# Attention with two stacks of 64 rows: the maxima's matmuls beside the scores', the values' matmuls between the halves

## The chip, the cores and the metric

The kernel runs on one core of one Trainium2 chip. The metric is the device time in microseconds (us) of one execution, the median of several. The core has five engines with queues of their own: TensorE (PE in the profile, with its weight loads as PEld), VectorE (DVE), ScalarE (ACT), GpSimd (POOL) and SyncE (SP, which here only issues DMAs). They wait for one another through semaphores.

## The reference

Two layers. Each is a cross-attention of x (8 batches, 256 rows, 128 channels) to a context (8 batches, 512 rows), followed by a mixture of 8 experts with two experts a token. Layer 0's attention is a difference of two softmaxes over the same values; layer 1's is a plain one with biases. There are 16 heads of 8 channels.

```python
# layer 0, attention
attn1 = jax.nn.softmax(jnp.einsum('bhqd,bhkd->bhqk', q1, k1) * SCALE, axis=-1)
attn2 = jax.nn.softmax(jnp.einsum('bhqd,bhkd->bhqk', q2, k2) * SCALE, axis=-1)
diff_attn = attn1 - lambda_full * attn2
x = jnp.einsum('bhqk,bhkd->bhqd', diff_attn, v1)
# then an RMS norm, the projection, a layer norm and the experts; layer 1 the same with one softmax
```

## The kernel before

The work of attention is cut into units: one batch with one of its softmaxes, 16 units in layer 0 and 8 in layer 1. Two units are one pass of an unrolled loop of 32 steps (`PAIR`), one unit is 16 steps (`UNIT`). Each engine has its own function, `att_tensor`, `att_vector`, `att_scalar`, `att_gpsimd` and `att_sync`, and walks the same steps in an order written out by hand. There is no planner.

**The stack.** Queries and keys are split into three bf16 parts whose sum is the fp32 number. The score of a head is a sum over six products of parts (`TERMS`), which are 6 terms x 8 channels = 48 rows. A half unit (8 heads) fills one of the four slots of the tile `stack`: 128 partitions, and in the free dimension 8 heads with 512 keys and 256 queries each. Partitions 8t to 8t+7 hold the eight channels of term t; ten DMAs of `att_sync` for a half unit (L618 to L622) place them. Rows 48 to 95 are zero, and rows 96 to 98 hold the negated row maxima of the queries in three bf16 parts against ones on the key side. A score therefore comes out with its row maximum already subtracted, and `exp` can be applied directly.

**A step on PE** (`emit` in `att_tensor`). Step s does three things for different stages of the work:

- four score matmuls (L724) for the current unit, 128 rows, 128 keys as weights, 256 queries moving, into one of two pairs of PSUM banks;
- two matmuls of maxima (L738) for the unit 16 steps ahead, 96 rows, 128 queries as weights and 512 keys moving, one for each 128-row tile of queries of one head, into the two banks `maxs`; each waits until DVE has reduced that bank's previous content (`mx_taken`);
- the values' matmuls (L755) of the step two back, four fp32 matmuls (two passes each, so eight records) onto four tiles of 32 columns; they wait for the exponential of that step.

Between the maxima and the values come the step's jobs, all through the one bank `misc`: transposes of context and x (`ct`, `xt`), projections of keys, queries and values (`k`, L648; `q`, L654; `v`, L657), the transposed maxima (`mt`, L663), the finished unit's transposes (`ot`, `on`), the output projection (`proj`, L677) and the router's (`rt`, `rs`, `rc`). In 16 steps there are 9 on average in layer 0 and 13 in layer 1.

**The other engines.** ACT takes the exponential of a step's four scores (L780), then evicts that step's jobs; the copy of a finished unit (`outT`, L773) stands ahead of the exponential of step 18 of the unit's count. DVE reduces each bank of maxima (L943, 128x512 to 128x1), and in between does the norms and the routing. POOL splits the parts of keys, queries and maxima (L1071 to L1076, L1133 to L1141). After the `mt` job ACT copies the rows (L800) and SP writes them into the stack (L628); the scores three steps later wait for them (`mrow_in`).

**At the start** POOL and DVE clear two slots of the stack each (L433, L484), DVE reorders the transposed weights (L493) and later sets the ones' rows with four memsets (L455). After the attention of a layer come its experts' matmuls (L1388, L1399, L1408), which the change does not touch.

Of the kernel before, what the change touches and what calls it, by code (L numbers as in the profile page):

```python
# [44 lines left out]
TROWS = len(TERMS) * HD  # L45
MROW = 96
STACK_DMAS = 10
# [122 lines left out]
def build(nc, a, out):  # L170

    L = [Layer(0), Layer(1)]
    with ExitStack() as ctx:
# [15 lines left out]
        ident = sb("ident", [P, P])  # L189
        identb = sb("identb", [P, P], BF16)  # L190

        stack = sb("stack", [P, 4, HH, KQ], BF16)
# [18 lines left out]
        max_parts = sb("max_parts", [P, 2, QT, 3, HH], BF16)  # L211
        max_rows = sb("max_rows", [3 * HH, 2, NQ], BF16)
# [14 lines left out]
        w_all = sb("w_all", [P, 10, D])  # L227
        bias_k = sb("bias_k", [P, 2])
# [105 lines left out]
        ones_done = sem("ones_done")  # L334
        gp_init = sem("gp_init")
# [9 lines left out]
        gate_ready = sem("gate_ready")  # L345
        carrier = sem("carrier")
# [6 lines left out]

        def heads_last(ap):

            return ap.rearrange("p (f h d) -> p f d h", f=2, h=HH)
# [23 lines left out]
        def start_sync(sp):  # L380
# [17 lines left out]
            for i, name in enumerate(("L0_xattn_lambda_1", "L0_xattn_lambda_2")):  # L398
                sp.dma_start(lam_in[:, i, :], a[name].rearrange("a h b c -> (a h b c)").partition_broadcast(P)
                             ).then_inc(w_in, 16)  # L400
            sp.dma_start(x_all[:, QT:TT, :], xs[:, QT:TT, :]).then_inc(x_start, 16)
            sp.dma_start(bias_o[:, 0, :], a["L0_xattn_proj_b"].partition_broadcast(P)).then_inc(bias_in, 16)

        def load_biases(sp):

            for f in range(2):
                r = slice(f * 64, f * 64 + 64)
                for col, src in ((bias_q, a["L1_xattn_b_q"]), (bias_k, a["L1_xattn_b_k"])):
                    sp.dma_start(col[r, 1:2], src[r].rearrange("(h d o) -> d h o", h=HH, o=1),
                                 allow_slow_non_contiguous=True).then_inc(bias_in, 16)  # L410
            for tile, src in ((bias_o[:, 1, :], a["L1_xattn_b_o"]), (bias_v[:, 1, :], a["L1_xattn_b_v"])):
                sp.dma_start(tile, src.partition_broadcast(P)).then_inc(bias_in, 16)
# [12 lines left out]
        W_DMAS = 10 - FIRST + 2 + 2 * 4 + 2  # L425
# [55 lines left out]
        def start_vector(dve):  # L481

            for c in range(2):
                nc.vector.memset(zero_view(c), 0.0).then_inc(zero_done, 1)  # L484
            transposed(dve, range(FIRST))

        def transposed(dve, which):

            for i in which:
                dve.wait_ge(wt_ready, i + 1)  # L490
                src = ps[:, i % 4, 0:D]
                if i in WQ[0] + WK[0] + WQ[1][:1] + WK[1][:1]:
                    ins = nc.vector.tensor_copy(w_all[:, i, :].rearrange("p (f d h) -> p f d h", f=2, d=HD),  # L493
                                                heads_last(src))
# [7 lines left out]
        def late_vector(dve):  # L502

            dve.wait_ge(w_in, 16 * W_DMAS)

# [15 lines left out]
            dve.wait_ge(zero_done, 4)  # L521
            for c in range(4):
                ones_rows(c)
# [15 lines left out]
        def late_tensor(pe):  # L539
# [5 lines left out]
            pe.wait_ge(wt_taken, 10)  # L545
            pe.wait_ge(gate_ready, 2)

# [31 lines left out]
        def att_sync(sp, layer):  # L579
# [3 lines left out]
            def emit(blk):  # L583
                at, live, some = blk.at, blk.live, blk.some
                for s in range(PAIR):
# [4 lines left out]
                    first = blk.j == -1 and s == 0  # L590
                    if w == W_LOAD and lead and live(v, layer.units) and not first:
# [7 lines left out]
                    for c_half, w_key, w_query in ((0, 8, 9), (1, 0, 0)):  # L599
                        for group, w_g in (("key", w_key), ("query", w_query)):  # L600
# [22 lines left out]
                    for name, u, no in blk.jobs(s):  # L623
                        if name == "mt":
# [3 lines left out]
                            sp.dma_start(stack[MROW:MROW + 3, slot, :, NK:KQ], max_rows[:, slot % 2, :]  # L628
# [5 lines left out]
        def att_tensor(pe, layer):  # L634
            n, z = layer.n, S[layer.n]

            def job(blk, s, name, u, no):
# [21 lines left out]
                elif name == "mt":  # L659
                    pe.wait_ge(z["mp_step"], at(lambda j: 4 * (u(j) + 1)))  # L660
                    for t in range(QT):
                        src = max_parts[:, (s + M_T) // 8 % 2, t].rearrange("p a h -> p (a h)")
                        ins = nc.tensor.transpose(misc_bf[0:3 * HH, t * P:(t + 1) * P], src, identb[:])  # L663
# [30 lines left out]

            def emit(blk):
                at, live, some = blk.at, blk.live, blk.some
                for s in range(PAIR):
# [15 lines left out]
                    if live(g, layer.steps):  # L713
# [4 lines left out]
                        if n == 0 and blk.j == 0 and s in (0, UNIT):  # L718

                            pe.wait_ge(ones_done, 2 if s == 0 else 4)  # L720
# [9 lines left out]
                    if live(gm, layer.steps):  # L730
                        slot = (s + UNIT) // 8 % 4
                        if s % 8 == 0:
                            cyc = lambda j: j + (s + UNIT) // PAIR
                            pe.wait_ge(z["stack_in"][slot], at(lambda j: 16 * STACK_DMAS * (cyc(j) + 1)))
# [914 lines left out]
```

## Time and profile before

| | |
|---|---|
| median of 3 runs | 1165.12 us (1163.18 to 1165.52) |
| the profiled execution | 1164.04 us |
| its span, first to last instruction | 1162.4 us |
| PE busy in the span | 1008.2 us (87%) |
| DVE busy | 788.9 us (68%) |
| ACT busy | 615.0 us (53%) |
| POOL busy | 433.6 us (37%) |
| mean granted clock of TensorE | 0.933 |

A line of a view names the engine, the line of the kernel, the operation, and output <- input with their shapes. "Busy" is the time covered by at least one such instruction. Matmul records overlap, so their mean is longer than the distance from one to the next. L724 are the scores, L738 the maxima, L755 the values, L943 DVE's reductions and L780 ACT's exponentials.

### The profile page before, as it was taken

To read this page: it belongs to the slowest core of one execution; us is meant where nothing else is said; L and a number is where in the kernel's file an instruction comes from. 1 tells how busy PE (TensorE), PEld (TensorE's weight loads), DVE (VectorE), ACT (ScalarE), POOL (GpSimd) and SP (SyncE) were. 2 spreads that over 40 slices of the span, in tenths; PEclk is the share of its full clock that TensorE was granted. 3 is DMA by queue.
4 is the path that set the end of the run, shared out by engine and by line. 5 is a ranking of instruction groups with operands and counts; after the bars stand their busy time and mean duration, and the time that the engine had idled before them with its cause. 6 is when DMAs were issued, how large, how long until landed. Compare 5 with 4: busy or idle time off the path is not lost.

```text
span 1162.4 us, 24846 instructions
## 1 busy us (share of the span) xinstructions
PE 1008.2 (87%) x7545; PEld 535.3 (46%) x7545; DVE 788.9 (68%) x2056; ACT 615.0 (53%) x897; POOL 433.6 (37%) x769
## 2 busy tenths in 40 slices
PE   3799999999999999983999945899999997199993
PEld 1144444444444444452666622444444444066662
DVE  4878778888888888824544437778878884544445
ACT  1167766667666767672433321476665665043341
POOL 5254544343434444224123322333445533413321
PEclk9799999999999999996999975899999999599997
DMA  3365452424242424111111133333444310111114
GB/s 88 58 171 129 99 146 39 96 39 95 39 95 41 89 48 88 27 48 60 38 42 43 42 95 57 51 54 66 92 115 105 88 31 11 32 38 42 43 44 120
DMA packets 82683, 79.77 MB, mean 69 GB/s; under 512 B 10552, under 2 KB 74560, under 8 KB 82592
## 3 DMA queue, kind: packets, MB, share of 16 engines
q1 hardware_dynamic: 71184, 45.48, 20.4%
q0 software_dynamic: 11408, 33.15, 9.9%
q8 instruction: 48, 0.79, 0.3%
q14 instruction: 43, 0.35, 0.1%
HBM read 28.09 MB, written 21.60 MB: 43 GB/s over the span
## 4 chain that ended last, share of the span: by engine, by line
PE 73%; DVE 11%; issue 4%; DMA 3%; POOL 3%; ACT 2%; SPq 2%; POOLq 1%; DVEq 0%; ACTq 0%
PE ps L724 15%; PE ps L755 15%; PE ps L738 13%; PE ps L1388 11%; PE ps L1408 6%; DVE row_max L943 5%; PE ps L1399 3%; PE ps L648 2%; DMA stack<-max_rows 1%; POOLq L1563 1%; DVE xn L1008 1%; PE ps L657 1%; PE ps L654 1%; DVE x_all L572 1%; PE ps L1380 1%
## 5 line engine op out<-in xcount | busy, mean ns | idle before, releaser
L943 DVE TENSOR_REDUCE row_max<-ps 128x1 f32<-128x512 f32 x768 | 501.0, 685 | 125.2 <-PE ps L738 119.2
L780 ACT ACTIVATE probs<-ps 128x1024 f32<-128x1024 f32 x384 | 393.0, 1024 | 184.6 <-PE ps L724 183.0
L738 PE MATMUL ps<-stack 96*128 96x512 bf16 x768 | 256.9, 401 | 45.2 <-DVE row_max L943 28.4
L755 PE MATMUL ps<-probs,vpad 128*32 128x256 f32 x3072 | 248.8, 392 | 0.4 <-ACT outT L773 0.3
L724 PE MATMUL ps<-stack 128*128 128x256 bf16 x1536 | 238.2, 278 | 4.0 <-DMA stack<-max_rows 4.0
L724 PEld LDWEIGHTS ps<-stack 128*128 128x128 bf16 x1536 | 120.5, 98 | 173.1 <-issue 121.1
L1388 PE MATMUL ps<-w_exp,s_rowsT 128*128 x312 | 149.5, 603 | 0.0
L1326 POOL DMA_INDIRECT results<-s_out,s_place x78 | 74.5, 955 | 199.6 <-DVE s_dest L1543 153.8
L738 PEld LDWEIGHTS ps<-stack 96*128 96x128 bf16 x768 | 76.0, 99 | 131.2 <-DVE row_max L943 103.1
L1349 ACT COPY s_hidT<-ps 128x512 f32<-128x512 f32 x78 | 45.6, 585 | 144.9 <-PE ps L1399 144.9
L755 PEld LDWEIGHTS ps<-probs,vpad 128*32 128x32 f32 x3072 | 63.6, 108 | 96.5 <-issue 66.7
L1531 DVE COPY s_out<-ps 128x128 f32<-128x128 f32 x78 | 22.7, 292 | 119.4 <-PE ps L1408 119.4
L1408 PE MATMUL ps<-w_exp,s_hidT 128*128 x624 | 82.4, 275 | 0.0
L1230 POOL DMA_INDIRECT rows_in<-t_rows,t_pos x64 | 63.7, 995 | 49.9 <-DVE t_pos L920 34.0
L1408 PEld LDWEIGHTS ps<-w_exp,s_hidT 128*128 128x128 f32 x624 | 75.8, 192 | 0.1
L1388 PEld LDWEIGHTS ps<-w_exp,s_rowsT 128*128 128x128 f32 x312 | 54.2, 194 | 39.2 <-issue 39.2
L1399 PEld LDWEIGHTS ps<-ident,s_hid 128*128 128x128 f32 x312 | 38.7, 141 | 43.2 <-DVE s_hid L1536 22.4
L1536 DVE TENSOR_TENSOR s_hid<-ps,s_act 128x512 f32<-128x512 f32 x78 | 54.0, 692 | 5.4 <-ACT s_act L1355 5.3
L1133 POOL CAST max_parts<-row_max 128x16 bf16<-128x16 f32 x48 | 9.5, 197 | 125.6 <-DVE row_max L943 125.6
L1380 PE MATMUL ps<-ident,s_rows 128*128 128x128 f32 x78 | 22.0, 282 | 31.1 <-DMA s_rows<-rows_in 31.1
L1399 PE MATMUL ps<-ident,s_hid 128*128 128x128 f32 x312 | 47.0, 273 | 2.2 <-DVE s_hid L1536 2.0
L1355 ACT ACTIVATE s_act<-ps 128x512 f32<-128x512 f32 x78 | 47.1, 604 | 3.0 <-PE ps L1388 3.0
(199 smaller groups left out, 1012.6 us busy)
## 6 DMA issues: line engine op xcount, KB each, us to landing
stack<-parts SPq DMA_DIRECT2D x192, 64.0 KB
rows_in<-zero_rows POOLq DMA_DIRECT2D x21, 520.0 KB, 5.4
w_exp<-in_L_ffn_w_dram POOLq DMA_DIRECT2D x40, 256.0 KB
stack<-parts SPq DMA_DIRECT2D x96, 96.0 KB
stack<-parts SPq DMA_DIRECT2D x192, 32.0 KB
s_rows<-rows_in SPq DMA_DIRECT2D x78, 65.0 KB, 1.8
ctx_sb<-in_ctx_dram SPq DMA_DIRECT2D x16, 256.0 KB, 3.1
w_exp<-results SPq DMA_DIRECT2D x32, 128.0 KB, 2.9
```

The costliest lines, as they stand in the source:

```text
L724: ins = nc.tensor.matmul(score[s % 2][:, i, :], stack[:, slot, 4 * pp + i, kt * P:(kt + 1) * P], stack[:, slot, 4 * pp + i, NK:KQ], start= ...
L738: nc.tensor.matmul(maxs[t], stack[0:MROW, slot, s % 8, NK + t * P:NK + (t + 1) * P], stack[0:MROW, slot, s % 8, 0:NK], start=True, stop=Tr ...
L755: ins = nc.tensor.matmul(oacc[32 * i:32 * i + 32, f, :], vpad[:, f, pp, kt, i, :], probs[:, sp_ % 4, i, :], start=(sp_ % UNIT == 0), stop= ...
L780: nc.scalar.activation(probs[:, s % 4], score[s % 2], ACT.Exp, scale=SCALE).then_inc(z["exp_done"], 1)
L943: nc.vector.tensor_reduce(row_max[:, c2, t, s % 8:s % 8 + 1], maxs[t], axis=AX.X, op=ALU.max, negate=True).then_inc(z["mx_taken"], 1)
L1230: nc.gpsimd.indirect_dma_start(out=rows_in, out_offset=bass.IndirectOffsetOnAxis(ap=t_pos[:, k, t:t + 1], axis=0), in_=t_rows[:, par, t, : ...
L1326: nc.gpsimd.indirect_dma_start(out=results, out_offset=bass.IndirectOffsetOnAxis(ap=s_place[:, i:i + 1], axis=0), in_=s_out[:, q % 2, :], ...
L1355: nc.scalar.activation(s_act[:, q % 2, :], up_ps[q % 2], ACT.Silu).then_inc(z["act_done"], 1)
L1388: ins = nc.tensor.matmul(dst, s_rowsT[:, t % 2, :], w_exp[:, k, ids[t], :].rearrange("p e f -> p (e f)"), start=True, stop=True)
L1399: ins = nc.tensor.transpose(hidT_ps[:, c * P:(c + 1) * P], s_hid[:, (t - 1) % 2, c * P:(c + 1) * P], ident[:])
L1408: ins = nc.tensor.matmul(down_ps[t % 2], s_hidT[:, t % 2, c * P:(c + 1) * P], w_exp[:, 2, ids[t - 2], c * P:(c + 1) * P].rearrange("p e f ...
L1536: nc.vector.tensor_tensor(s_hid[:, q % 2, :], gate_ps[q % 2], s_act[:, q % 2, :], ALU.mult).then_inc(z["hid_done"], 1)
```

## The change: what it does

- A half unit's stack now has 128 partitions in two groups of 64 rows; each group holds four of its eight heads. Term t of group g is on every eighth row (`stack[t::8]`), the maxima's parts on rows 6, 22, 38, 54 of each group (`MROW::16`, three parts and one row of zeros). The stack's free size halves.
- Every score and maximum uses 64 rows. `beside(blk, s, m)` issues one maximum of group m and two scores of group 1-m. A step is now: waits, `beside(0)`, the values' matmuls of the step two back, `beside(1)`, the jobs. Before it was scores, maxima, jobs, values.
- The two maxima of a step belong to two heads and one tile of queries, where they were two tiles of one head. Their number and size in columns are the same.
- The maxima's matmul now runs over the row-maximum rows too, so these are set to zero by one more DMA for a half unit (`no_rows`, 11 instead of 10); the rows of maxima go to 8 partitions instead of 3.
- The ones' rows are written once by a DMA of SP instead of four memsets on DVE. The weights' columns are reordered by four copies each (`by_group`) instead of one. Layer 1's biases of q and k are loaded as columns and reordered by one small matmul, instead of four strided DMAs.

```diff
-TROWS = len(TERMS) * HD
-MROW = 96
-STACK_DMAS = 10
+ROWS = 64
+MROW = 6
+STACK_DMAS = 11
+G, HB = 2, 2
+H4 = HH // G
+MP = 4
...
-        stack = sb("stack", [P, 4, HH, KQ], BF16)
+        stack = sb("stack", [P, 4, H4, KQ], BF16)
+        one_rows = sb("one_rows", [ROWS // 8, NK], BF16)
+        no_rows = sb("no_rows", [G * MP * H4, NQ], BF16)
...
-        def ones_rows(c):
-
-            nc.vector.memset(stack[MROW:P, c, :, 0:NK].bitcast(F32), TWO_ONES).then_inc(ones_done, 1)
+        def ones_rows(sp):
+
+            sp.wait_ge(zero_done, 4)
+            sp.wait_ge(one_set, 2)
+            sp.dma_start(stack[MROW::16, :, :, 0:NK].rearrange("p s h c -> p (s h) c"),
+                         one_rows[:].rearrange("p (o c) -> p o c", o=1).broadcast_to([ROWS // 8, 4 * H4, NK])
+                         ).then_inc(ones_done, 16)
...
+        def by_group(dst, src):
+
+            to = dst.rearrange("p (f g d q i) -> p f g d q i", f=2, g=G, d=HD, q=2)
+            of = src.rearrange("p (f q g i d) -> p f g d q i", f=2, q=2, g=G, i=HB)
+            for f in range(2):
+                for g in range(G):
+                    ins = nc.vector.tensor_copy(to[:, f, g], of[:, f, g])
+            return ins
...
+                            if group == "query":
+                                sp.dma_start(stack[MROW::16, slot, :, NK:KQ], no_rows[:]).then_inc(z["stack_in"][slot], 16)
                             for t, (qp, kp) in enumerate(TERMS):
                                 src = parts[64 * c_half:64 * c_half + 64, par]
-                                dst = stack[8 * t:8 * t + 8, slot]
+                                dst = stack[t::8, slot]
...
-                            sp.dma_start(stack[MROW:MROW + 3, slot, :, NK:KQ], max_rows[:, slot % 2, :]
+                            sp.dma_start(stack[MROW::16, slot, :, NK:KQ], max_rows[:, slot % 2, :]
                                          ).then_inc(z["mrow_in"][slot % 2], 16)
...
+            def beside(blk, s, m):
+
+                gs = lambda j: PAIR * j + s
+                gm = lambda j: PAIR * j + s + UNIT
+                if blk.live(gm, layer.steps):
+                    if blk.some(gm, 1):
+                        pe.wait_ge(z["mx_taken"], blk.at(lambda j: 2 * gm(j) + m - 1))
+                    rows = stack[ROWS * m:ROWS * (m + 1), (s + UNIT) // 8 % 4, s % 8 // QT]
+                    t = s % QT
+                    nc.tensor.matmul(maxs[m], rows[:, NK + t * P:NK + (t + 1) * P], rows[:, 0:NK], start=True, stop=True
+                                     ).then_inc(z["mx_ready"], 1)
+                if blk.live(gs, layer.steps):
+                    o = 1 - m
+                    for i in range(HB):
+                        rows = stack[ROWS * o:ROWS * (o + 1), s // 8, HB * (s // 4 % 2) + i]
+                        ins = nc.tensor.matmul(score[s % 2][:, HB * o + i, :], rows[:, s % 4 * P:(s % 4 + 1) * P],
+                                               rows[:, NK:KQ], start=True, stop=True)
+                    if m == 1:
+                        ins.then_inc(z["qk_done"], 1)
+
...
-                        for i in range(4):
-                            ins = nc.tensor.matmul(score[s % 2][:, i, :],
-                                                   stack[:, slot, 4 * pp + i, kt * P:(kt + 1) * P],
-                                                   stack[:, slot, 4 * pp + i, NK:KQ], start=True, stop=True)
-                        ins.then_inc(z["qk_done"], 1)
-
...
-                        for t in range(QT):
-                            if some(gm, 1):
-                                pe.wait_ge(z["mx_taken"], at(lambda j: 2 * gm(j) + t - 1))
-                            nc.tensor.matmul(maxs[t], stack[0:MROW, slot, s % 8, NK + t * P:NK + (t + 1) * P],
-                                             stack[0:MROW, slot, s % 8, 0:NK], start=True, stop=True
-                                             ).then_inc(z["mx_ready"], 1)
-                    for name, u, no in blk.jobs(s):
-                        job(blk, s, name, u, no)
+                    beside(blk, s, 0)
 
                     gp = lambda j: PAIR * j + s - 2
                     if live(gp, layer.steps):
...
                         ins.then_inc(z["pv_done"], 1)
+                    beside(blk, s, 1)
+                    for name, u, no in blk.jobs(s):
+                        job(blk, s, name, u, no)
```

## Rows read from the trace of the kernel before

**Rows 1.** The page, slices of part 2, 29 us each.

```profile
PE   3799999999999999983999945899999997199993
DVE  4878778888888888824544437778878884544445
PEclk9799999999999999996999975899999999599997
```

**Rows 2.** Stretches: busy us (instructions) of PE, PEld, DVE, ACT, POOL; then L943 alone.

```profile
80.00:485.00 405.00, 393.71 (x3454) 185.12 (x3453) 332.99 (x713) 279.03 (x348) 166.34 (x330) 1.00 0.38 80
760.00:940.00 180.00, 171.05 (x1467) 85.29 (x1466) 146.37 (x334) 117.93 (x153) 81.39 (x157) 0.97 0.40 85
...
80.00:485.00 405.00, 291.40 (x446) 1.00 0.38 80
760.00:940.00 180.00, 118.56 (x181) 0.97 0.40 85
```

**Rows 3.** Timeline from 320 us: start, duration, engine, line, what, count.

```profile
320.07 0.61 PE L724 MATMUL ps<-stack 128*128 128x256 bf16 x4
...
320.51 0.60 PE L738 MATMUL ps<-stack 96*128 96x512 bf16 x2
...
321.02 1.29 DVE L943 TENSOR_REDUCE row_max<-ps 128x1 f32<-128x512 f32 x2 [0.58 <-issue]
...
321.04 0.64 PE L755 MATMUL ps<-probs,vpad 128*32 128x256 f32 x8
...
321.61 0.61 PE L724 MATMUL ps<-stack 128*128 128x256 bf16 x4
...
322.06 0.69 PE L738 MATMUL ps<-stack 96*128 96x512 bf16 x2
...
322.36 0.10 PEld L738 LDWEIGHTS ps<-stack 96*128 96x128 bf16 x1 [0.31 <-DVE row_max L943]
...
322.48 1.29 DVE L943 TENSOR_REDUCE row_max<-ps 128x1 f32<-128x512 f32 x2 [0.17 <-PE ps L738]
```

**Rows 4.** The same, narrow windows: second matmuls; then the chain's piece for L648.

```profile
320.73 0.38 PE L738 MATMUL ps<-stack 96*128 96x512 bf16 x1
...
321.28 0.40 PE L755 MATMUL ps<-probs,vpad 128*32 128x256 f32 x4
...
326.30 0.86 PE ps L648 x2
```

**Rows 5.** Waits of PE from 80 to 485 us; the maxima's group from 760 to 975.

```profile
PE ps L738 <- DVE row_max L943: 9.3, 21, 0.6
...
L738 PE MATMUL ps<-stack 96*128 96x512 bf16 x200 | 64.0, 389 | 9.1 <-DVE row_max L943 8.9
```

**Rows 6.** L773's copy; the maxima's row, an issue and a landing.

```profile
L773 ACT COPY outT<-ps 128x512 f32<-128x512 f32 x24 | 14.0, 585 | 9.2 <-PE ps L755 8.6
...
331.15 0.77 SPq L628 DMA_DIRECT2D stack<-max_rows  x1
...
54.09 2.24 DMA stack<-max_rows
```

**Rows 7.** L780 alone near the end of layer 0's attention.

```profile
487.00:510.00 23.00, 17.06 (x17) 1.00 0.24 66
```

**Rows 8.** Timeline of the start.

```profile
0.92 5.25 POOL L433 MEMSET stack<- 128x3072 f32 x2 [0.29 <-POOLq L1640]
...
9.85 0.93 DVE L493 COPY w_all<-ps 128x128 f32<-128x128 f32 x4 [2.39 <-PE ps L536]
...
16.32 0.50 DVE L509 COPY raw_perm<-raw 128x64 f32<-128x64 f32 x4 [2.59 <-DMA lam_in<-in_L_xattn_lambda_dram]
...
25.13 2.56 SPq L622 DMA_DIRECT2D stack<-parts  x4
...
31.45 1.76 DVE L455 MEMSET stack<- 32x2048 f32 x1 [0.38 <-issue]
...
32.15 1.01 PE L738 MATMUL ps<-stack 96*128 96x512 bf16 x2 [7.80 <-DMA stack<-parts]
```

More of the change, by code:

```diff
@@ L404, in load_biases @@
         def load_biases(sp):
[L406 to L410, printed above, removed]
             for tile, src in ((bias_o[:, 1, :], a["L1_xattn_b_o"]), (bias_v[:, 1, :], a["L1_xattn_b_v"])):
@@ L520, in late_vector @@
             nc.vector.tensor_copy(w_gate[:, 0, :], ps[:, 2, 0:E]).then_inc(gate_ready, 1)
-            dve.wait_ge(zero_done, 4)
-            for c in range(4):
-                ones_rows(c)
+            dve.wait_ge(bias_ready, 2)
+            for i, col in enumerate((bias_q, bias_k)):
+                nc.vector.tensor_copy(col[:, 1:2], ps[:, 3, i:i + 1]).then_inc(bias_ready, 1)
         def start_tensor(pe):
@@ L545, in late_tensor @@
             pe.wait_ge(wt_taken, 10)
+            pe.wait_ge(bias_ready, 1)
+            nc.tensor.matmul(ps[:, 3, 0:2], grouped[:], bias_raw[:], start=True, stop=True).then_inc(bias_ready, 1)
             pe.wait_ge(gate_ready, 2)
+            pe.wait_ge(bias_ready, 4)
         def apart(eng):
@@ L590, in emit @@
                     first = blk.j == -1 and s == 0
+                    if n == 0 and first:
+                        ones_rows(sp)
                     if w == W_LOAD and lead and live(v, layer.units) and not first:
@@ L936, in emit @@
                     c2 = s // 8 % 2
-                    for t in range(QT):
+                    h, t = s % 8 // QT, s % QT
+                    for g in range(G):
                         if live(gm, layer.steps):
-                            dve.wait_ge(z["mx_ready"], at(lambda j: 2 * gm(j) + t + 1))
-                            if s % 8 == 0 and t == 0 and some(lambda j: gm(j) // 8, 2):
+                            dve.wait_ge(z["mx_ready"], at(lambda j: 2 * gm(j) + g + 1))
+                            if s % 8 == 0 and g == 0 and some(lambda j: gm(j) // 8, 2):
                                 dve.wait_ge(z["mp_step"], at(lambda j: 4 * (gm(j) // 8 - 1)))
-                            nc.vector.tensor_reduce(row_max[:, c2, t, s % 8:s % 8 + 1], maxs[t], axis=AX.X,
+                            nc.vector.tensor_reduce(row_max[:, c2, t, H4 * g + h:H4 * g + h + 1], maxs[g], axis=AX.X,
                                                     op=ALU.max, negate=True).then_inc(z["mx_taken"], 1)
-                        if t == 0:
+                        if g == 0:
                             chain(blk, s, 0)
@@ L1130, in emit @@
                                 pool.wait_ge(z["job_ready"], at(lambda j: layer.order[("mt", c(j) - 2)] + 1))
-                            part = [max_parts[:, q, :, k, :] for k in range(3)]
+                            part = [max_parts[:, q, :, :, k, :] for k in range(3)]
+                            whole = row_max[:, q].rearrange("p t (g h) -> p t g h", g=G)
+                            rest = max_rest[:].rearrange("p t (g h) -> p t g h", g=G)
                             apart(pool)
-                            nc.gpsimd.tensor_copy(part[0], row_max[:, q]).then_inc(z["mp_step"], 1)
+                            nc.gpsimd.tensor_copy(part[0], whole).then_inc(z["mp_step"], 1)
                             pool.wait_ge(z["mp_step"], at(lambda j: 4 * c(j) + 1))
-                            nc.gpsimd.tensor_tensor(max_rest[:], row_max[:, q], part[0], ALU.subtract
+                            nc.gpsimd.tensor_tensor(rest, whole, part[0], ALU.subtract
                                                     ).then_inc(z["mp_step"], 1)
@@ L1138, in emit @@
                             apart(pool)
-                            nc.gpsimd.tensor_copy(part[1], max_rest[:]).then_inc(z["mp_step"], 1)
+                            nc.gpsimd.tensor_copy(part[1], rest).then_inc(z["mp_step"], 1)
                             pool.wait_ge(z["mp_step"], at(lambda j: 4 * c(j) + 3))
-                            nc.gpsimd.tensor_tensor(part[2], max_rest[:], part[1], ALU.subtract
+                            nc.gpsimd.tensor_tensor(part[2], rest, part[1], ALU.subtract
                                                     ).then_inc(z["mp_step"], 1)
```

40 lines of the change are left out of this document (23 added, 17 removed).

## The prediction

> **What bounds the kernel now.** I read four views. The page's strips of slices come first [rows 1]: in slices 3 to 17 and 27 to 33 the PE is busy nine tenths of the time or more, at full clock or nearly, while DVE stands at seven or eight tenths. These are the two attention parts; the parts between are the experts' matmuls, which the change leaves alone. Second, the stretches [rows 2]. From 80 to 485 us there are 446 reductions, two a step, so 223 steps of 1.816 us; in each, PE is busy 1.766, DVE 1.493 and ACT 1.251 us. From 760 to 940 us (second layer) 181 reductions are 90 steps of 2.00 us: PE 1.90, DVE 1.63, ACT 1.31. Third, the timeline of single steps [rows 3]. A step without a job starts its score matmuls at 320.07 and the next at 321.61: 1.54 us. Inside it the maxima start at 320.51, the values at 321.04. The second matmul of the maxima starts 0.22 after the first, the second pass of the values 0.24 after the first [rows 4]. So one 512-column matmul streams for 0.21 to 0.22 us, four scores take 0.44, and 0.31 from the second maximum to the values is 0.21 of streaming and 0.10 of something else; the values' 0.57 is 0.24, 0.21 of streaming, and 0.12 before the next scores. The rest of a step is jobs: 1.816 - 1.545 = 0.27 us in layer 0, 0.48 for each of its nine in 16 steps. In layer 1 the surplus is 0.455, of which the waits of L738 on DVE are near 0.085 (9.1 us in 107 steps, rows 5), leaving 0.37. Fourth, who waits [rows 5]: in layer 0 PE is held up on DVE for 9.3 us of 405. PE is the bound, with DVE 0.3 us a step behind it.
>
> **Part 1: pairing the matmuls.** Before, a step streams 4 x 0.11 for scores and 2 x 0.22 for maxima, 0.88 us. After, one maximum (64 rows, 512 columns) and two scores (64 rows, 256 columns each) of the other half stand together. If they overlap fully, a half takes 0.22; not at all, 0.44. No row shows two tiles of rows at once. The nearest one is the values' eight matmuls on four tiles of 32 columns: 0.57 us in all, where one fp32 matmul of 512 columns in L648 needs 0.86 on the chain [rows 4], hence 0.43 for 256 and 1.7 for four. They overlap almost fully, so I take 0.22 plus 0.05 (half of one recorded weight load of 0.10, rows 3) for the second tile's weights: 0.27. PE's step without a job is then 0.27 (half 0), 0.10, 0.45 and 0.12 (values and the two changes of shape), 0.27 (half 1) = 1.21 us.
>
> Going from full-width matmuls to the values' 32-column tiles and back costs 0.10 and 0.12 here, while from scores to maxima, 128 to 96 rows, the gap is the 0.11 of any score [rows 3, 4]. A job (full height) used to stand among full-height matmuls; now it stands between 64-row ones. I take one more pair of such gaps, 0.22, for each job, bounded by nothing below.
>
> The Trainium skill, TensorEngine Tiling (Array Packing), "Key Properties", has a rule that speaks against this change: a change of tiling mode, not of tile, drains the engine. The trace agrees at 0.10 and 0.12. By it every job pays the pair of gaps; were it untrue for rows, the steps would be two thirds of 0.045 and 0.065 shorter, 12 us in all.
>
> **Part 2: what is late next.** Both reductions used to follow two adjacent matmuls; now they are 0.94 us apart. From a maximum's start to its reduction 0.42 us pass (322.06 to 322.48), from a reduction's end to the released weight load 0.05 (322.31, half a pair of 1.29 after 321.67, to 322.36) [rows 3]. Take half 0 of step s at time 0: values at 0.37, half 1 at 0.94, its reduction from 1.36 to 2.01, the next step's first reduction until 2.65, and half 0 of step s+2 at 2.70. Two steps cost 2.70, 1.35 us each, against DVE's bare 1.29 and PE's 1.21. PE has 0.14 us to spare in such a step, no more, since there are only two banks of maxima. So the step falls from 1.545 to 1.35, not to 1.21.
>
> **Part 3: what comes on top, in us a step.**
> - Jobs keep their own 0.27 (layer 1: 0.37). They stand behind half 1, ahead of the next half 0. Nine jobs in 16 steps (13 in layer 1, from the job list), each with 0.22 for its two gaps less the 0.14 to spare, 0.08: 0.045 a step (0.065). Bounds: nothing to 0.22 each, 0 to 0.18.
> - DVE's other work is 333.0 - 291.4 = 41.6 us in 223 steps, 0.19 (layer 1: 146.4 - 118.6 in 90, 0.31) [rows 2]. It was hidden in DVE's idle time. About half falls where a job holds PE anyway: 0.10 (0.16).
> - The copy of the finished unit, L773, 0.585 us [rows 6], stands on ACT behind the exponential of the step that multiplies the unit's last values, and the next step's values wait for the copy. That exponential now begins after half 1 rather than after the scores, some 0.7 us later in the step. It starts 0.37 after half 1 does, ends at 1.40, the copy at 2.0; the values want it at about 1.4 (half 0.27, the output projection as one job of 0.48, its gaps 0.22, half 0.27, gap 0.10). 0.6 us a unit is 0.04. Before, the copy ended 2.2 into the step and the next values came at 1.54 + 0.97 = 2.5: no wait.
> - The maxima's row: transposed at step 5 of 8, copied by ACT behind the exponential, written by DMA in 2.2 us or more, wanted at step 8 [rows 6]. Now the copy ends about 1.9 into its step (the scores' 0.44, 1.02 for the exponential with 0.15 ahead of it, 0.35); with 2.24 for the DMA that is 4.1, and step 8 is 3 x 1.545 + 0.5 of jobs = 5.1 away: 1.0 to spare. After, it ends 2.7 into its step (0.94, 0.37, 1.02, 0.35), and the steps between are shorter, so nothing is spare: late by up to 0.4 us twice in 16 steps, 0 to 0.05. I put 0.02. The new DMA writes 8 partitions, not 3; its landing I leave at 2.2, between 1.8 and 2.8.
>
> These add up to 0.205 (0.285; the layers' 0.04 and 0.02 alike), but a stall on one engine hides another's: a late job lets DVE catch up. I count two thirds: 0.14 (0.19). Layer 0: 1.35 + 0.27 + 0.14 = 1.76, 0.06 less than now, in the 240 steps that have both kinds of matmul: -14 us. Layer 1: 1.35 + 0.37 + 0.19 = 1.91, -0.09 in 112 steps: -10 us. The 16 steps without maxima at each layer's end take 1.35 now (17 exponentials in 23 us) [rows 7], of which ACT's is 1.02; after, exponential, step, exponential is 0.05 + 1.11 + 0.15 + 1.02 = 2.33 for two steps, near 1.17 each, jobs on top: 0, at most +2. The 16 steps of maxima alone at each layer's start keep their two matmuls and two reductions: unchanged.
>
> **Part 4: ends and queues.** POOL's two memsets of the stack head the chain with 5.25 us and halve: -2.6 [rows 8]. Four copies of weights of 0.29 become sixteen; at the 0.125 of the small raw_perm copies 2.0 instead of 0.93: +1.1. Four memsets of ones (the last ends at 33.2) leave DVE, but the first maximum is released by a DMA at 32.1, so only 0.5 is won. One DMA more for each half unit on SP is 0.64 of issue: +0.6 at each layer's start. The bias DMAs and the ones' DMA are issued ahead of the stack's first ones, which wait for POOL's split: nothing. Sum about -1 (from -3 to +2; 16-partition destinations could land sooner). In the steady part SP issues 11 DMAs of 0.64 and 0.77 for a row of maxima, twice in 28 us a unit; POOL's four splits keep their 0.2. Neither queue fills.
>
> **The sum.** -14 - 10 - 1 = -25 on the profiled run's 1164.0 (span 1162.4 and 1.6 around it), which is 1.1 under the median of 1165.1: forecast 1140.
>
> **Rivals.**
> 1. *Nothing hides: the new waits add in full.* Layer 0: 1.35 + 0.27 + 0.205 = 1.825, +2 us; layer 1: 2.005, 0; start -1: 1167 as a median. For it: DVE, ACT's two-step path and the row's DMA are all within 0.2 us of the limit; against it: DVE at 1.49 leaves 0.3 idle to catch up in. Chance 0.20.
> 2. *The tiles of rows don't overlap.* Place: each half. Price: PE's step is 0.44 + 0.10 + 0.57 + 0.44 = 1.55, then jobs 0.27 and switches 0.12: 1.94, +0.12 x 240 = 30; layer 1 1.55 + 0.37 + 0.18 = 2.10, +0.10 x 112 = 11; 1205. It decides once a half exceeds 0.38 us, where 2h + 0.67 + 0.39 meets 1.816. For it: no row shows rows side by side; against: the columns do overlap. Chance 0.16.
> 3. *DVE and PE interleave cleanly,* with the shape changes hidden: 1.35 + 0.27 = 1.62 and 1.72, -47 and -31, start -1: 1086. DVE would be at 92 per cent in layer 0, which no stretch of this trace reaches. Chance 0.12.
> 4. *The pairs are not what matters:* ACT's later start makes exp the bound. Two-step path 0.05 + 1.33 + 1.02 = 2.4, 1.20 a step, plus ACT's other 0.23, 1.43: below 1.76, so it goes. Chance 0.02, 1175.
>
> **How the numbers follow.** The forecast has 0.50, its own range 1120 to 1160 (the additions counted at none to nine tenths). Rival 3 extends it downward, 1 and part of 2 upward. Leaving out about 2 in 10 gives 1108 to 1190. A measurement of this kernel tells about 0.2% (2.3 us) from nothing. Faster: 0.50 + 0.12 + 0.05 of rival 1 = 0.67. Same: 0.08 of rival 1. Slower: 0.07 of rival 1, 0.16, 0.02 = 0.25.
>
> **What would show it.** Right: the step without a job takes 1.35 us; in a half, the score matmuls start with the maximum, not 0.2 behind it; half 1 starts 0.94 after half 0; DVE is busy 84 to 87% in layer 0; PE's idle time names row_max as its releaser, and once a unit outT. A half of 0.44 means rival 2. Steps at 1.8 with short halves and many different releasers mean rival 1. The forecast is wrong if jobs cost much more than 0.22 extra, or if the halves reach 0.38.

## The result

The changed kernel takes 1154.9 us (median of four runs, 1153.2 to 1158.3) against 1164.2 us before: a ratio of 0.991, 95% interval 0.989 to 0.994. It is faster, by 9 us where 25 were forecast. The profiled execution of after is the longest of its four (1158.3 us, span 1156.6), so its trace shows 5.8 us less than that of before. Some executions of a kernel are slower at a lower granted clock; of the kernels below only e1 had such, two of its five, and its time and ratio are of the other three.

The page after; the strips are slices of 29 us, below them the costliest groups (busy us, mean ns | idle before, releasers). They answer to [rows 1, 5 and 6]:

```profile
PE   3889888989898988883999946899889887199992
DVE  4877878888888888625444438788888883544445
PEclk9998999999999999976999975699998898599997
...
L977 DVE TENSOR_REDUCE row_max<-ps 128x1 f32<-128x512 f32 x768 | 508.9, 686 | 109.3 <-PE ps L729 97.0
L729 PE MATMUL ps<-stack 64*128 64x512 bf16 x768 | 309.4, 418 | 76.4 <-DVE row_max L977 49.5
L785 PE MATMUL ps<-probs,vpad 128*32 128x256 f32 x3072 | 256.3, 407 | 20.4 <-ACT outT L806 19.7
```

PE's nines have become eights and nines: it now waits. Of the 49.5 us behind row_max 28.4 were there before, and the 19.7 us behind outT are new. These are PE's waits in the kernel before, over its whole span (us, times, longest):

```profile
PE ps L738 <- DVE row_max L943: 28.4, 68, 1.7
PE ps L755 <- ACT outT L773: 0.3, 2, 0.2
```

The same two stretches as [rows 2], after the change:

```profile
80.00:485.00 405.00, 355.09 (x3515) 127.72 (x3512) 341.12 (x727) 283.83 (x354) 173.96 (x341) 0.97 0.26 81
760.00:940.00 180.00, 157.68 (x1483) 59.43 (x1481) 151.31 (x347) 119.21 (x154) 84.00 (x164) 0.93 0.28 86
```

PE is busy 88% of the first stretch and no longer 97%, DVE 84 instead of 82, and the granted clock is 0.97 and 0.93 where it was 1.00 and 0.97.

**The pairs overlap fully.** A step without a job, then half 0 and the values of the next (timeline; start, duration):

```profile
327.12 0.39 PE L729 MATMUL ps<-stack 64*128 64x512 bf16 x1
327.12 0.39 PE L735 MATMUL ps<-stack 64*128 64x256 bf16 x2
327.44 0.64 PE L785 MATMUL ps<-probs,vpad 128*32 128x256 f32 x8
328.01 0.39 PE L729 MATMUL ps<-stack 64*128 64x512 bf16 x1
328.01 0.39 PE L735 MATMUL ps<-stack 64*128 64x256 bf16 x2
...
328.31 0.39 PE L729 MATMUL ps<-stack 64*128 64x512 bf16 x1
...
328.63 0.64 PE L785 MATMUL ps<-probs,vpad 128*32 128x256 f32 x8
```

Maximum and scores start within 0.01 us of each other. From the start of half 0 to the values is 0.32 us (0.22 of streaming, 0.10 more), and from the values to half 1 is 0.57. The next half 0 could start 0.22 to 0.23 us later. PE's own step is 1.12, a bit under the 1.21 of the forecast; this one takes 1.19. The Trainium skill, TensorEngine Tiling (Array Packing), "Key Properties", says that tiles load and multiply in parallel and that a change of mode drains; this trace agrees with both, the gap being 0.10 to 0.12 for 64-row tiles as well.

**Where the time went.** From the starts of the 384 exponentials in both traces (us; a step's exponential stands for the step):

```
stretch                                   before   after   change   forecast
start to the first exponential              57.4    53.9     -3.5      -1
layer 0, steps 0 to 239                    434.0   426.9     -7.1     -14
layer 0, last 16 steps, no maxima           21.3    26.9     +5.6       0
to layer 1's first exponential             225.5   226.3     +0.8       0
layer 1, steps 0 to 111                    217.6   213.5     -4.1     -10
layer 1, last 16 steps                      21.0    22.5     +1.5       0
to the end                                 185.5   186.6     +1.1       0
```

The means by place in the unrolled loop say more (us from one exponential to the next; layer 0, steps 32 to 223, six passes):

```
step       0    1    2    3    4    5    6    7    8    9   10   11   12   13   14   15
before   1.60 1.66 1.92 2.56 1.39 2.18 2.84 1.98 1.58 2.04 1.55 3.01 1.55 1.63 1.55 1.78
after    1.39 2.92 1.87 2.30 1.16 3.31 2.11 1.96 1.50 1.80 2.07 2.31 1.20 1.48 1.21 2.07
step      16   17   18   19   20   21   22   23   24   25   26   27   28   29   30   31
before   1.55 2.11 1.51 2.46 1.50 1.63 1.55 1.99 1.55 2.07 1.55 1.56 1.77 1.62 1.89 1.81
after    1.26 2.59 1.17 2.27 1.19 1.49 1.21 2.25 1.25 1.80 1.60 1.20 1.59 1.43 1.79 2.27
```

A plain step, one without a job (12, 14, 18, 20, 22, 27), falls from about 1.55 to about 1.20. Steps 1 and 17, where the values wait for the unit's copy, lose 1.26 and 0.48. The transposes of the maxima (13, 21, 29) cost 0.08 above a plain step before and 0.26 after. Of the rest, some gain and some lose.

### The profile page after: what moved, and what is told of

Same layout as the page of the kernel before. It is cut to its first block, busy times and chain, and to the rows that moved or that the text cites. A ratio compares the mean times of both kernels' runs of the same rounds, so it can differ in the third digit from the quotient of the medians.

```text
span 1156.6 us, 25098 instructions
## 1 busy us (share of the span) xinstructions
PE 952.4 (82%) x7547; PEld 433.1 (37%) x7547; DVE 790.4 (68%) x2079; ACT 612.9 (53%) x897; POOL 431.9 (37%) x769
## 4 chain that ended last, share of the span: by engine, by line
PE 63%; DVE 12%; issue 9%; DMA 4%; ACT 4%; SPq 3%; POOL 3%; POOLq 1%; DVEq 0%; ACTq 0%
PE ps L785 14%; PE ps L729 12%; PE ps L1424 12%; DVE row_max L977 6%; PE ps L1444 6%; PE ps L735 6%; PE ps L1435 3%; DMA stack<-max_rows 2%; PE ps L673 2%; POOLq L1599 1%; PE ps L682 1%; SPq L1333 1%; PE ps L679 1%; ACT probs L813 1%; ACT outT L806 1%
## 5 line engine op out<-in xcount | busy, mean ns | idle before, releaser
L977 DVE TENSOR_REDUCE row_max<-ps 128x1 f32<-128x512 f32 x768 | 508.9, 686 | 109.3 <-PE ps L729 97.0
L729 PE MATMUL ps<-stack 64*128 64x512 bf16 x768 | 309.4, 418 | 76.4 <-DVE row_max L977 49.5
L735 PE MATMUL ps<-stack 64*128 64x256 bf16 x1536 | 299.9, 285 | 3.1 <-DMA stack<-max_rows 2.4
L785 PE MATMUL ps<-probs,vpad 128*32 128x256 f32 x3072 | 256.3, 407 | 20.4 <-ACT outT L806 19.7
L729 PEld LDWEIGHTS ps<-stack 64*128 64x128 bf16 x768 | 71.3, 94 | 340.8 <-DVE row_max L977 190.0
L1567 DVE COPY s_out<-ps 128x128 f32<-128x128 f32 x78 | 22.8, 292 | 119.8 <-PE ps L1444 119.8
L735 PEld LDWEIGHTS ps<-stack 64*128 64x128 bf16 x1536 | 84.6, 95 | 21.9 <-issue 16.2
L1416 PE MATMUL ps<-ident,s_rows 128*128 128x128 f32 x78 | 22.2, 284 | 31.0 <-DMA s_rows<-rows_in 31.0
```

What stands on the lines that cost most here:

```text
L729: nc.tensor.matmul(maxs[m], rows[:, NK + t * P:NK + (t + 1) * P], rows[:, 0:NK], start=True, stop=True).then_inc(z["mx_ready"], 1)
L735: ins = nc.tensor.matmul(score[s % 2][:, HB * o + i, :], rows[:, s % 4 * P:(s % 4 + 1) * P], rows[:, NK:KQ], start=True, stop=True)
L785: ins = nc.tensor.matmul(oacc[32 * i:32 * i + 32, f, :], vpad[:, f, pp, kt, i, :], probs[:, sp_ % 4, i, :], start=(sp_ % UNIT == 0), stop= ...
L977: nc.vector.tensor_reduce(row_max[:, c2, t, H4 * g + h:H4 * g + h + 1], maxs[g], axis=AX.X, op=ALU.max, negate=True).then_inc(z["mx_taken" ...
```

## The experiments

Each is timed against the kernel before on the same chip in three rounds, which comes to 1165 to 1167 there. Ratios are to it, with a 95% interval; the differences in us are between medians, and between two kernels timed on different chips they are good to some 3 us.

**The new order without the tiles** (e2). The kernel before, 128 and 96 rows, with scores, maxima, values and jobs issued in the new order:

```diff
+                    def part(t):
...
+                            nc.tensor.matmul(maxs[t], stack[0:MROW, of, s % 8, NK + t * P:NK + (t + 1) * P],
...
+                            for i in (2 - 2 * t, 3 - 2 * t):
...
+                    part(0)
                     gp = lambda j: PAIR * j + s - 2
...
+                    part(1)
+                    for name, u, no in blk.jobs(s):
+                        job(blk, s, name, u, no)
```

> The kernel before with the new order alone: two scores and a maximum, the values, two scores and a maximum, the jobs; all on 128 or 96 rows as before. Theory (the order has a price of its own, because the exponential starts later): PE's own work is unchanged at 1.54 us a step, but the copy of the finished unit makes the values wait about 1 us in each of 24 units and the row of maxima comes late: +20 to +35 us, 1185 to 1200. Rival (the order is free or useful, by spreading the two reductions): 1155 to 1167.

1205.6 us, ratio 1.033 (1.031 to 1.035): +39, a little above the theory's +35. Plain steps stay at 1.55, so PE's work is the same. PE's waits in the whole span:

```profile
PE ps L733 <- DVE row_max L947: 26.2, 51, 2.3
PE ps L756 <- ACT outT L777: 21.3, 22, 1.4
```

Row_max is no more than before (28.4); the copy's 21.3 were 0.3 before. What else the order costs is taken up in e12.

**The tiles without the new order** (e3). The changed kernel with both halves and the jobs ahead of the values:

```diff
                     beside(blk, s, 0)
+                    beside(blk, s, 1)
+                    for name, u, no in blk.jobs(s):
+                        job(blk, s, name, u, no)
...
                         ins.then_inc(z["pv_done"], 1)
-                    beside(blk, s, 1)
-                    for name, u, no in blk.jobs(s):
-                        job(blk, s, name, u, no)
```

> The changed kernel with the old order: both halves together, then the jobs, then the values. The tiles of 64 rows and their pairs stay. Theory (the order is the change's cost): the waits for the finished unit's copy and for the row of maxima go back to the few us of the kernel before, the 16 steps without maxima take 1.33 us again instead of 1.68, and the steps of layer 0 fall from 1.77 to about 1.70: 1115 to 1135. Rival (the order is what makes the pairs work, since PE would stand before the second bank of maxima with the values behind it): 1155 to 1175.

1127.2 us, ratio 0.964 (0.960 to 0.969): -40. Without the new order the change is worth four times what it is with it. The stall that the rival feared is there: PE stands before the second bank with the values behind it, and there are more waits on row_max than in the changed kernel (56.8 us against 49.5):

```profile
302.54 0.39 PE L729 MATMUL ps<-stack 64*128 64x512 bf16 x1 [0.21 <-DVE row_max L977]
...
303.51 0.39 PE L729 MATMUL ps<-stack 64*128 64x512 bf16 x1
303.51 0.09 PEld L729 LDWEIGHTS ps<-stack 64*128 64x128 bf16 x1 [0.41 <-DVE row_max L977]
```

Plain steps lie between 1.20 and 1.55 (step 12 at 1.55, 13 at 1.20), so the new order does shorten them. It pays more elsewhere. (With the tiles came all the rest of the change, the reordered weights and the DMA of ones; these were not tried apart.)

**The unit's copy early** (e4). One constant, on ACT alone:

```diff
-P_O, P_OT, P_ON, P_PROJ = 18, 25, 31, 33
+P_O, P_OT, P_ON, P_PROJ = 17, 25, 31, 33
```

> The changed kernel with the copy of a finished unit one step earlier on ACT, ahead of the exponential of that step instead of behind it (one constant, 18 to 17). Theory (the values wait for that copy, 14.7 us in layer 0 and about 5 in layer 1 by the trace): most of it goes, -12 to -20 us, 1135 to 1143; the exponential behind the copy is 0.2 to 0.3 us late once a unit. Rival (the wait only moves to the scores, which then wait for the late exponential): within 4 us of 1155.

1133.2 us, ratio 0.971 (0.970 to 0.973): -22 against the changed kernel, a little more than the theory's 12 to 20. This is the wait in the changed kernel, in the timeline after:

```profile
319.78 1.02 ACT L813 ACTIVATE probs<-ps 128x1024 f32<-128x1024 f32 x1 [0.23 <-issue]
320.27 0.09 PEld L729 LDWEIGHTS ps<-stack 64*128 64x128 bf16 x1
320.70 0.58 ACT L806 COPY outT<-ps 128x512 f32<-128x512 f32 x1
321.33 0.64 PE L785 MATMUL ps<-probs,vpad 128*32 128x256 f32 x8 [0.66 <-ACT outT L806]
```

The copy waits for the exponential ahead of it, which now starts late. The values wait for the copy, and half 1, which the next exponential needs, is queued behind the values. In e4 the wait on outT is gone and steps 1 and 17 take 1.45 and 1.65. The 22 us are little more than the 19.7 that PE waited.

**The copy early in the order-only kernel** (e12), the same constant in e2:

> The kernel before in the new order, with the unit's copy one step earlier. Theory (half of the order's price of 39 us is the values' wait for that copy, 21.3 us of PE's waits): 1182 to 1187. Rival (the copy is hidden behind other waits): 1198 to 1206.

1182.5 us, ratio 1.015 (1.013 to 1.018), as the theory had it: the copy is 21 (by the ratios) to 23 of the order's 39 us. Of the 17 that remain, part is in the transposes of the maxima, 1.86 us instead of 1.63 in steps 13, 21 and 29, though they are the same two instructions:

```profile
306.18 0.38 PE L738 MATMUL ps<-stack 128*128 128x256 bf16 x2
306.49 0.23 PE L663 MATMUL ps<-identb,max_parts 128*24 128x128 bf16 x1
```

From the first of the two scores to the transpose are 0.31 us instead of the 0.22 that two scores take: the 0.10 of a change of shape. The transposes' output has 24 columns, which fits a 32-column tile like the values'. They used to stand directly ahead of the values, and such a step took 0.08 more than a plain one. In the new order they stand among full-width matmuls and take 0.31 more. That the two shapes count as one is inferred from these times.

**The scores together in the steps without maxima** (e8):

```diff
                     beside(blk, s, 0)
+                    ahead = not live(gm, layer.steps)
+                    if ahead:
+                        beside(blk, s, 1)
...
-                    beside(blk, s, 1)
+                    if not ahead:
+                        beside(blk, s, 1)
```

> The changed kernel, but in the steps that have no maxima (the last 16 of each layer) all four scores stand ahead of the values again. Theory (there the late exponential alone sets the pace: 26.9 us for 16 steps in layer 0 and 22.5 in layer 1, against 21.3 and 21.0 before): -5 to -7 us, 1148 to 1150. Rival (those steps are slow because TensorE's granted clock fell to 1.2 GHz for 10 us there, which the order does not touch): within 2 us of 1155.

1146.7 us, ratio 0.984 (0.981 to 0.987): -8. The last 16 steps take 22.2 and 17.9 us in the two layers instead of 26.9 and 22.5. In the changed kernel they look like this, with waits for the exponential:

```profile
486.47 0.39 PE L735 MATMUL ps<-stack 64*128 64x256 bf16 x2
487.07 0.39 PE L735 MATMUL ps<-stack 64*128 64x256 bf16 x2 [0.22 <-ACT probs L813]
487.39 0.64 PE L785 MATMUL ps<-probs,vpad 128*32 128x256 f32 x8
...
488.39 1.02 ACT L813 ACTIVATE probs<-ps 128x1024 f32<-128x1024 f32 x1 [0.46 <-PE ps L735]
```

In layer 0 the rival had a large part of it. From 495.0 to 505.4 the granted clock was at the lower level, 1.2 GHz, and a step's eight values took 1.08 instead of 0.64 us; it followed a wait of 1.6 us for a row of maxima:

```profile
493.27 0.39 PE L735 MATMUL ps<-stack 64*128 64x256 bf16 x2 [1.61 <-DMA stack<-max_rows]
...
495.00:505.40 10.40, 10.40 (x70) 3.01 (x66) 0.78 (x2) 5.62 (x7) 0.00 (x0) 0.51 0.00 0
```

The same 16 steps, in the same order and with nearly the same waits, stayed at full clock in e9 (below). Here they are whole, first in the changed kernel, then in e9 (the third number from the end is the granted clock):

```profile
480.82:507.74 26.92, 24.35 (x214) 8.01 (x217) 4.38 (x16) 17.20 (x21) 6.33 (x11) 0.81 0.17 56
463.52:486.32 22.80, 20.29 (x214) 7.30 (x217) 4.11 (x16) 16.87 (x20) 6.53 (x12) 1.00 0.22 67
```

So 10.2 us at the lower level cost 4.1, or 0.40 for each. Without them the late scores cost about 1.5 us in layer 0 (22.8 against 21.3 before) and 1.5 in layer 1, where no such stretch lies. In layer 1 e8 wins 4.6 by its order alone; in layer 0 it has 3.4 us at the lower level instead of 10.2, and what of its 4.7 is the order's is open.

**Copy and ends together** (e11), e4 and e8 in one kernel:

> The changed kernel with the unit's copy one step earlier on ACT, and all four scores ahead of the values in the steps without maxima. Theory: the two gains add, 1133 - 8: 1123 to 1128, level with the tiles in the old order (1127). Rival: 1131 to 1135.

1126.5 us, ratio 0.967 (0.964 to 0.970), within the noise of e3. With the copy moved, and the old order kept in the steps without maxima, the new order is neither better nor worse than the old one on tiles.

**The row of maxima early** (e5 in the changed kernel, e6 with the copy, e7 in e3):

```diff
-M_T = 3
+M_T = 4
```

> The changed kernel with the transposes of the maxima's row, its copy and its DMA one step earlier in every 8 (one constant, 3 to 4). Theory (the row comes late for the scores of every eighth step: 9.3 us of PE's waits in the changed kernel's trace, 8.9 of it in layer 0): -6 to -12 us against the changed kernel's 1155, 1143 to 1149. Rival (the wait is a few long ones from SP's queue, or DVE's reductions hold the step anyway): within 3 us of 1155.

> The changed kernel with the unit's copy and the maxima's row both one step earlier. Theory: the two waits are separate, so the gains add: 1133 of the copy alone less 6 to 12, 1121 to 1127. Rival (what one wait gives up, DVE or the other takes): 1131 to 1135.

> The tiles with the old order, and the maxima's row one step earlier. Theory: PE's wait for that row, 7 to 12 us in the trace of the tiles alone, goes: 1115 to 1121, the fastest of all. Rival: 1125 to 1129, as without it.

1155.4, 1139.4 and 1131.5 us (0.992, 0.977, 0.970): nothing, +6 against e4 and +4 against e3. None of the three theories held; e5 came out as its rival had it. In e5 the maxima's waits for the row fell from 9.3 us to 3.7 and others are in their place, and step 28 went from 1.59 to 3.05 us:

```profile
PE ps L729 <- DVE row_max L977: 48.5, 92, 3.0
PEld ps L707 <- ACT max_rows L833: 14.9, 11, 1.4
PE ps L707 <- ACT max_rows L833: 12.9, 11, 1.2
```

L707 is `rt`, the router's transposes. They stood in step 12 of a unit; the row moved from 13 into 12 as well, and both use the one bank for jobs. So `rt` waits for the row's copy, which waits for the exponential.

**The two apart** (e13 on e11, e14 on e3): the row early and `rt` a step later.

```diff
-M_T = 3
+M_T = 4
-R_STATS, R_AGGR, R_RSTD, R_ROWS, R_XT, R_SCORE, R_COUNT, R_SCATTER = 34, 35, 35, 38, 44, 46, 56, 63
+R_STATS, R_AGGR, R_RSTD, R_ROWS, R_XT, R_SCORE, R_COUNT, R_SCATTER = 34, 35, 35, 38, 45, 46, 56, 63
```

> The changed kernel with the copy early, the scores together in the steps without maxima, the maxima's row a step earlier, and the router's transposes (rt) one step later, so that they no longer share a step with that row. Theory (the row's wait is real and was only traded for the wait of rt behind the row's copy, 12.9 us, in the run with the row alone): 1126.5 less 8 to 12, 1114 to 1119. Rival (rt is late now for the router's scores in the next step, or DVE holds the steps): 1124 to 1130.

> The tiles with the old order, the maxima's row a step earlier and rt a step later. Theory: 1127 less 8 to 12, 1115 to 1120. Rival: 1124 to 1132, as without.

1120.9 us (0.959, 0.957 to 0.962) and 1115.9 us (0.957, 0.955 to 0.958): -6 against e11, between the theory and the rival, and -11 against e3, as forecast (by the ratios -9 and -9). The two moves together are worth that; `rt` alone was not tried. PE's waits for the row fell by less, from 13.0 to 8.5 us and from 11.0 to 8.9. With them went time at the lower clock in layer 0's first 240 steps, from 31 to 14 us and from 30 to 17. How much each gave is not shown. e14, the tiles in the old order with the row and a job moved, is the fastest kernel here, 51 us under before. PE's longest waits in it:

```profile
PE ps L729 <- DVE row_max L977: 51.5, 122, 2.7
PE ps L1416 <- DMA s_rows<-rows_in: 31.3, 4, 15.9
```

OutT is not among them. What the steps wait for most is DVE; no run shortened its reductions in this order.

**Shorter reductions** (e9 in the changed kernel, e10 in the kernel before). Only the first 256 of the 512 keys are reduced, so the maximum that is subtracted is that of half the keys:

```diff
-... maxs[g], axis=AX.X,
+... maxs[g][:, 0:256], axis=AX.X,
```

> The changed kernel with DVE's reductions over the first 256 keys instead of 512, so the maximum is that of half the keys; all else as it is. A reduction falls from 0.65 us to about 0.38. Theory (the steps are held by the loop of maximum, reduction, next maximum: PE's waits on row_max are 49.5 us and DVE is busy 84% of them): the steps fall to PE's own pace, 1.12 + 0.27 of jobs + 0.10 of changes of shape and the unit's copy, about 1.6 in layer 0: -50 to -70 us against 1155, 1085 to 1105. Rival (ACT's exponential, started after the second half, is the next bound right behind DVE): -10 to -30 us, 1125 to 1145.

> The kernel before with the same shortened reductions (first 256 keys). Theory (PE alone bounds it, DVE has 0.3 us a step to spare): at most what PE waits for DVE, 28 us in all with the phases of maxima alone: -10 to -20 us, 1145 to 1155. Rival (DVE bounds the kernel before as well): -40 us or more.

1117.0 (0.959, 0.955 to 0.963) and 1134.9 us (0.974, 0.971 to 0.977). Both missed, in opposite directions. The kernel before gains 30 us, not 10 to 20: of these, 9 in layer 0's steps, 14 in layer 1's, 6 ahead of the two layers' first exponentials. So DVE did hold it in places, although PE was busy 97% in layer 0 and 95% in layer 1. Of layer 1's 14 a part may be the clock, which was at the lower level there for 3 us instead of 15. The changed kernel gains 38, of which 14 and 17 in the two layers' steps (layer 1 with 14 us at the lower clock instead of 31); its plain steps fall from 1.20 to 1.11, PE's own pace, and the waits for outT (15.0 us from 80 to 470) stay. DVE busy 61% is no bound any more:

```profile
80.00:470.00 390.00, 347.23 (x3512) 131.55 (x3513) 237.24 (x726) 282.83 (x354) 173.45 (x340) 0.96 0.26 79
...
PE ps L785 <- ACT outT L806: 15.0, 15, 1.5
```

**No overlap within a half** (e1): maximum and scores on the same group of rows.

```diff
-                    o = 1 - m
+                    o = m
```

> The changed kernel with one edit: the maximum and the two scores that stand together use the same group of 64 rows, so they cannot overlap. Nothing else moves. Theory (the overlap is what the change wins, and it costs its full price when gone): a half goes from the 0.22 us of the changed kernel's trace to 0.44, a step without a job from 1.20 to about 1.55, the steps of layer 0 from 1.77 to about 2.0; 352 steps by 0.2 is +70 us: 1220 to 1230. Rival (DVE's reductions and their way back bound the steps, and PE has room): less than 0.1 us a step, 1155 to 1185.

1268.1 us, ratio 1.088 (1.086 to 1.090), more than any theory said. A single half takes 0.44 us as expected (0.54 with the change of shape behind it), but where two halves adjoin, the second half's maximum is on the other group and overlaps the first's scores:

```profile
302.06 0.45 PE L729 MATMUL ps<-stack 64*128 64x512 bf16 x2
...
302.66 0.64 PE L785 MATMUL ps<-probs,vpad 128*32 128x256 f32 x8
```

Two halves take 0.50 us and the change of shape 0.10, and plain steps still take 1.17 to 1.26. So the edit took the overlap away only where a job stands between the halves. A part of the loss is the clock: its granted clock over the span was 0.88, the changed kernel's 0.90 to 0.92. The run does not price the overlap.

## Why the prediction was wrong

The direction was right, and so was the mechanism of the pairs; the size was not: 9 us instead of 25. Step by step:

- **Part 1, the pairs: right.** A half is 0.22, with the second tile's weights hidden (0.05 forecast), and the changes of shape 0.10 and 0.12. PE's step is 1.12, not 1.21.
- **Part 2, the loop through DVE: too pessimistic.** 1.35 was forecast for a plain step, 1.20 came. Two reductions in a row take 1.27 to 1.29 us (four in 2.48), so 1.20 cannot last. A job before a plain step may let DVE get ahead, and a plain step rarely has another behind it; this was not tested.
- **Part 3, jobs: too cheap.** 0.08 a job rested on 0.14 us that PE would have to spare in a plain step. At 1.20 little of it is left: the transposes of the maxima rose from 0.08 to 0.26 above a plain step, the k job (step 19) from 0.91 to 1.07, the q job (23) from 0.44 to 1.05. The first of these has another reason that I did not see: it shared the values' tile, and lost it by the order (e12). Parts 2 and 3 were off in opposite senses. With the copy out of the way (e4) they cancel: layer 0's mean step is 1.73 us, as the forecast has it without its term for the copy.
- **Part 3, the unit's copy: the failed step.** "0.6 us a unit is 0.04", then cut to two thirds: about 10 us in all. Taking the wait away gives 22 (e4), 0.9 us a unit. The working fits single places (a wait of 0.66 at 321.33), but over the span there are 22 waits of 0.9 on average and up to 1.5. And the factor of two thirds did not hold for it: no other stall hid it, and 19.7 us of waits came out as 22 of time. In the changed kernel layer 0's mean step is 1.79, where 1.76 was forecast.
- **Part 3, the steps without maxima: about right.** "0, at most +2" stands against +5.6 and +1.5, but of the 5.6 some 4 are the clock (e8). By the two-step path each second step waits for ACT, as the forecast had it.
- **Part 3, the maxima's row:** forecast 0.02 a step, some 5 us; PE waits 11.7 us for it in the changed kernel and 4.0 in the one before. Moving it with `rt` gives 6 and 11 (e13, e14). Its bound of 0.05 was nearer.
- **Part 4, the ends:** the first exponential is 3.5 us early, not 1. The first reduction starts at 28.31 instead of 33.25 us. The last of the stack's DMAs lands in 1.91 us, where before 4.4 went by from its issue to the first maximum; the bound of -3 spoke of it.
- **Not in the forecast: the clock.** In layer 0's first 240 steps 27 us are at the lower level, 3 before; in layer 1's 112 steps 31, 15 before; and 10 of the 27 us of layer 0's last steps, none before. At the 0.40 of e8 and e9 these 50 us more would cost 20. This is an estimate: the 0.40 was read in steps without maxima. Kernels on 128 rows had 3 to 6 us of it in layer 0's first 240 steps, those with tiles from 3 (e6) and 7 (e5) to 37 (e9). e1 is left out of this. In all five pairs of kernels that differ by the row a step earlier, two of them also by `rt`, it fell there, by 13 to 21 us. Which idle time of PE the clock answers to was not tried.

Of the rivals, the first (the waits add in full, 1167) described the place best: the pairs overlap, there are many releasers, and what is gained in plain steps is given back. It was too high because plain steps did better than 1.35. Rival 2 is out by the timeline. Rival 3 is out by the gaps of 0.10 and 0.12 and by a mean step of 1.79. Rival 4 is out for the steps with maxima; at the layers' ends ACT is the bound.

Between 25 and 9 lie 16 us. The copy cost 12 more than counted, which e4 shows, and the clock up to 20 by the estimate. Together they are more than the 16; against them stand 2.5 us won at the start and the cheaper plain steps. The two also overlap, since e4 had 12 us less at the lower clock in the two layers' steps, some 5 us by the same estimate. So the copy's share is shown within that, and how the rest divides is open. That the forecast lies even as near as it does is in part luck, since plain steps and jobs were off in opposite senses.

## What to carry to other kernels

When PE is made faster, price every wait that stands on another engine's path from the place of the moved instruction, with all that is queued behind the waiting one, and do not discount it by a general factor. Read the granted clock of each stretch before and after: new gaps on PE came with more time at its lower level here. Two changes in one (tiles, order) are worth undoing one at a time: here the tiles were worth -40 us and the order +30 on top of them, and of that +30 all but a little went by moving one copy and keeping the old order in the steps without maxima. A job that is moved is to be checked against its new neighbours' tile shape, and against the jobs already in that step.

## What the runs showed that was not expected

- Two tiles of 64 rows run side by side at no cost: 512 and 2 x 256 columns in 0.22 us, starts 0.00 to 0.01 apart.
- The gap at a change of tile shape is 0.10 to 0.12 us between 64-row, 128-row and 32-column shapes alike. A transpose with 24 or 32 output columns behaves as one of the 32-column shape: its step takes 0.08 us above a plain one when it stands beside the values, and 0.26 to 0.31 elsewhere.
- The stack DMAs into 16 partitions, every eighth one, land sooner than those of the same size into 8 adjacent ones: the last one ahead of layer 1's first maximum took 1.86 us instead of 4.64. The share of the DMA engines fell from 0.38 to 0.26 from 80 to 485 us at 80 and 81 GB/s.
- The kernel before gained 30 us from shorter reductions while its PE was busy 97% and 95%: a busy share near one did not mean that the others cost nothing.
- The same 16 steps took 26.9 us with 10.2 us of them at the lower clock level, and 22.8 us with none.
